# Sharing the int8 rounding of weights between two engines, with a reordered opening and output product split in columns

**Trace summary.** How to read it: one execution, slowest core, us unless ns; L and a number is a source line. 1 busy time by engine, 2 the same in 40 slices (tenths; PEclk the granted TensorE clock), 3 DMA queues, 4 the chain that set the end, 5 groups by cost and what they waited for, 6 DMA issues and landing times.

```text
span 408.9 us, 8226 instructions; the slowest of 8 cores (406.6 to 408.9 us)
## 1 busy us (share of the span) xinstructions
PE 379.1 (93%) x3317; PEld 190.9 (47%) x3317; DVE 289.1 (71%) x460; ACT 256.9 (63%) x390; POOL 222.3 (54%) x261
## 2 busy tenths in 40 slices
PE   5889989999999999999999999899979999999985
PEld 2444723233333333333335556764656666666433
DVE  3779687978797878784015646698978999950454
ACT  2754257876777777768763232536877897998232
POOL 4025034976966577654131385545667888888020
PEclk9998999999999999999999999999999999999989
DMA  7986761011120111210001125410232333201600
GB/s 189 314 169 158 108 187 52 2 52 53 33 72 24 30 53 54 57 46 2 2 3 51 53 73 160 156 28 2 69 94 74 112 99 109 73 0 28 166 0 26
DMA packets 15793, 31.01 MB, mean 76 GB/s; under 512 B 2095, under 2 KB 5449, under 8 KB 15721
## 3 DMA queue, kind: packets, MB, share of 16 engines
q1 hardware_dynamic: 15755, 30.48, 27.0%
HBM read 28.86 MB, written 1.62 MB: 75 GB/s over the span
## 4 chain that ended last, share of the span: by engine, by line
PE 56%; DVE 16%; ACT 15%; DMA 8%; issue 4%; SPq 1%; DVEq 0%; ACTq 0%
PE a_ps L790 10%; ACT a_p L496 8%; PE a_ps L807 7%; PE a_ps L749 5%; PE a_ps L776 5%; DMA a_v<-in_wq 5%; DVE a_mpart L1617 5%; PE a_ps L1759 5%; DMA hT<-in_norm_w 3%; PE a_ps L1775 3%; PE a_ps L831 3%; PE a_ps L811 2%; PE f_ps L1148 2%; PE f_ps L1999 2%; DVE f_wmax L1307 1%
## 5 line engine op out<-in xcount | busy, mean ns | idle before, releaser
L584 DVE TENSOR_REDUCE a_mpart<-a_ps 128x2 f32<-128x1024 f32 x96 | 113.7, 1220 | 18.9 <-PE a_ps L749 17.7
L496 ACT ACTIVATE a_p<-a_ps 128x1024 f32<-128x1024 f32 (+1 forms) x104 | 104.7, 1022 | 32.5 <-PE a_ps L776 30.8
L1477 POOL TENSOR_TENSOR loan<-loan 128x512 f16<-128x512 f32 (+1 forms) x60 | 71.4, 1202 | 25.6 <-ACT loan L1562 25.0
L790 PE MATMUL a_ps<-a_p,a_v 128*32 128x256 f32 (+1 forms) x832 | 66.2, 391 | 0.2 <-ACT a_p L496 0.2
L1759 PE MATMUL a_ps<-a_q,a_k 98*128 98x512 f16 (+1 forms) x180 | 48.9, 379 | 0.2
L1617 DVE TENSOR_REDUCE a_mpart<-a_ps 128x1 f32<-128x512 f32 (+1 forms) x64 | 38.5, 634 | 9.3 <-PE a_ps L1736 8.7
L1561 ACT ACTIVATE loan<-a_ps 128x512 f32<-128x512 f32 (+1 forms) x60 | 36.6, 610 | 12.3 <-PE a_ps L1759 11.6
L1775 PEld LDWEIGHTS a_ps<-a_v,loan 128*128 128x128 f16 (+1 forms) x480 | 36.6, 96 | 15.2 <-ACT a_wo L1551 2.0
L776 PE MATMUL a_ps<-a_q,a_k 64*128 64x512 f16 (+1 forms) x208 | 40.7, 388 | 0.9 <-ACT a_p L496 0.8
L1775 PE MATMUL a_ps<-a_v,loan 128*128 128x194 f16 (+1 forms) x480 | 40.4, 227 | 1.1 <-ACT a_wo L1551 0.6
L749 PE MATMUL a_ps<-a_k,a_q 64*128 64x512 f16 (+1 forms) x224 | 33.8, 334 | 4.2 <-ACT a_p L496 3.2
(11 more groups left out here) (250 smaller groups left out, 619.2 us busy)
## 6 DMA issues: line engine op xcount, KB each, us to landing
a_k<-in_ctxT SPq DMA_DIRECT2D x4, 800.5 KB, 13.5
a_aT<-in_wq SPq DMA_DIRECT2D x12, 256.0 KB, 2.7
a_stage<-in_wo SPq DMA_DIRECT2D x12, 256.0 KB, 2.7
f_raw<-in_Wd SPq DMA_DIRECT2D x4, 688.0 KB, 7.4
f_raw<-in_Wg SPq DMA_DIRECT2D x5, 512.0 KB, 3.6
f_raw<-in_Wu SPq DMA_DIRECT2D x5, 512.0 KB, 3.9
a_v<-in_wq SPq DMA_DIRECT2D x2, 512.0 KB, 13.1
a_v<-in_wo SPq DMA_DIRECT2D x1, 1024.0 KB, 7.1
```

The costliest lines, as they stand in the source:

```text
L496: act.activation(p_buf[0:n, e % NP, :, :], psum[0:n, bank:bank + 2, :], ACT.Exp, scale=float(HD) ** -0.5).then_inc(s_exp, 1)
L584: ins = dve.tensor_reduce(parts[:, :, m], psum[:, bank:bank + 2, 0:ln], AX, ALU.max)
L790: ins = pe.matmul(oT[row:row + VW, :], v_all[0:n, t, s * NG + g, :], p_buf[0:n, e % NP, s, r * QL:(r + 1) * QL], start=t == 0, stop=t == T ...
L1477: pool.tensor_tensor(p16[0:n, buf, 1, :], p32[0:n, buf, :], p16[0:n, buf, 0, :], ALU.subtract).then_inc(s_plo, 1)
```

**Starting point.**

| what | before |
|---|---|
| median of 3 runs | 412.77 us (411.23 to 454.0) |
| the profiled execution, its own time | 410.72 us |
| its span, slowest core (core 6) | 408.9 us; cores 406.6 to 408.9 |
| busy: PE, DVE, ACT, POOL | 93%, 71%, 63%, 54% |
| chain that ended last | PE 56%, DVE 16%, ACT 15%, DMA 8%, issue 4% |

**Computes.**

```python
x = x + L0_xattn(layernorm(x), ctx)
x = x + L0_ffn(layernorm(x))
x = x + L1_xattn(layernorm(x), ctx)      # 16 heads, 4 key heads, head size 96, 1857 keys
x = x + L1_ffn(layernorm(x))

def L1_xattn(latents, context, Wq, Wk, Wv, Wo):
    hidden = concatenate([context, latents], axis=1)
    q, k, v = latents @ Wq.T, hidden @ Wk.T, hidden @ Wv.T
    out = softmax(q k^T / sqrt(96)) v
    return out @ Wo.T

def L1_ffn(x, rmsnorm_weight, Wg, Wu, Wd):   # I = 1376, D = 512
    x = x * rsqrt(mean(x * x) + EPS) * rmsnorm_weight
    q, s = quant(x)                          # s = max|x| / 127 by row, q = clip(round(x / s))
    gate = (q @ quant(Wg).T) * s * wsg       # the weights are rounded by row in the same way
    up = (q @ quant(Wu).T) * s * wsu
    q2, s2 = quant(silu(gate) * up)
    return (q2 @ quant(Wd).T) * s2 * wsd
```

**Change tried.** The maximum of the first int8 group is taken in the opening, ahead of VectorE's first score maximum, and both halves of its rounding are done by GpSimd in the opening. Of every other group VectorE rounds the first half and GpSimd the second; for a group of one tile the halves are halves of its columns. The first of the key products stands ahead of TensorE's wait for the first queries, and VectorE's low part of the last queries stands behind the shift of group 0. The output product is made in two halves of 256 columns in two banks, each with its own addition to x and its own statistics in the attention's end. TensorE's spare matmuls before the last feed-forward are 21 in place of 17.

```diff
--- before.py
+++ after.py
@@ -1201,6 +1201,7 @@
     ROUND = 1.5 * 2.0 ** 23 + BIAS
     NRAW, HB, EVERY = 3, 8, 3
     ROUNDED, TURN, PLACE = 1, 3, 2
+    AHEAD = 1
 
     def __init__(self, nc, stack, norm_w, Wg, Wu, Wd, pool16):
 
@@ -1237,7 +1238,7 @@
         self.wsg, self.wsu = (sb(n, [P, I], F32) for n in ("wsg", "wsu"))
         self.wsd, self.norm_w = (pool16(2 * D).bitcast(F32) for n in range(2))
         self.wmax, self.wscale, self.winv = (sb(n, [P, self.NI], F32) for n in ("wmax", "wscale", "winv"))
-        self.rows = sb("rows", [self.NI, P], F32)
+        self.rows, self.stats = sb("rows", [self.NI, P], F32), sb("stats", [P, 2, 6], F32)
         self.given = norm_w
         self.scale_dram = nc.dram_tensor("f1_scales", (self.NI, P), F32, kind="Internal").ap()
 
@@ -1249,7 +1250,7 @@
         self.s_pad, self.s_step, self.s_wq, self.s_wq1 = (sem(n) for n in ("pad", "scale_step", "wq", "wq_second"))
         self.s_turned, self.s_placed, self.s_flip, self.s_flipped, self.s_scales = (
             sem(n) for n in ("turned", "placed", "flip", "flipped", "scales"))
-        self.steps = 0
+        self.s_stats, self.steps = sem("stats"), 0
 
     def raw_of(self, g):
         G = self.groups[g]
@@ -1297,39 +1298,43 @@
         dve.wait_ge(self.s_step, self.steps)
 
     def on_dve(self, dve, e):
-        if e in self.begins:
-            g = self.begins.index(e)
-            G = self.groups[g]
-            rows, tiles = G["rows"], slice(G["first"], G["first"] + G["n"])
-            if g == 0:
-                dve.wait_ge(self.s_pad, 1 + self.NRAW)
-            dve.wait_ge(self.s_raw[g % self.NRAW], 16 * (g // self.NRAW + 1))
-            self.step(dve, dve.tensor_reduce(self.wmax[0:rows, tiles],
-                                             self.raw_of(g).rearrange("p (t n) -> p t n", t=G["n"]), AX, ALU.max,
-                                             apply_absolute_value=True))
-            self.step(dve, dve.tensor_scalar(self.wscale[0:rows, tiles], self.wmax[0:rows, tiles], 1.0 / self.QMAX,
-                                             self.FLOOR, ALU.mult, ALU.max))
-            self.step(dve, dve.reciprocal(self.winv[0:rows, tiles], self.wscale[0:rows, tiles]))
-        if e - self.ROUNDED in self.begins:
+        if e in self.begins[self.AHEAD:]:
+            self.maximum(dve, self.begins.index(e))
+        if e - self.ROUNDED in self.begins[self.AHEAD:]:
             g = self.begins.index(e - self.ROUNDED)
             self.rounded(dve, g, 0).then_inc(self.s_wq, 1)
 
+    def maximum(self, dve, g):
+        G = self.groups[g]
+        rows, tiles = G["rows"], slice(G["first"], G["first"] + G["n"])
+        if g == 0:
+            dve.wait_ge(self.s_pad, 1 + self.NRAW)
+        dve.wait_ge(self.s_raw[g % self.NRAW], 16 * (g // self.NRAW + 1))
+        self.step(dve, dve.tensor_reduce(self.wmax[0:rows, tiles],
+                                         self.raw_of(g).rearrange("p (t n) -> p t n", t=G["n"]), AX, ALU.max,
+                                         apply_absolute_value=True))
+        self.step(dve, dve.tensor_scalar(self.wscale[0:rows, tiles], self.wmax[0:rows, tiles], 1.0 / self.QMAX,
+                                         self.FLOOR, ALU.mult, ALU.max))
+        self.step(dve, dve.reciprocal(self.winv[0:rows, tiles], self.wscale[0:rows, tiles]))
+
     def rounded(self, eng, g, n):
         G = self.groups[g]
-        part = self.raw_of(g)[:, n * G["width"]:(n + 1) * G["width"]]
-        return eng.tensor_scalar(part, part, self.winv[0:G["rows"], G["first"] + n:G["first"] + n + 1], self.ROUND,
-                                 ALU.mult, ALU.add)
-
-    def in_pairs(self, g):
-
-        return sum(G["n"] == 2 for G in self.groups[:g + 1])
+        half = G["n"] * G["width"] // 2
+        part = self.raw_of(g)[:, n * half:(n + 1) * half]
+        tile = G["first"] + (n if G["n"] == 2 else 0)
+        return eng.tensor_scalar(part, part, self.winv[0:G["rows"], tile:tile + 1], self.ROUND, ALU.mult, ALU.add)
+
+    def ahead_on_pool(self, pool):
+        for g in range(self.AHEAD):
+            pool.wait_ge(self.s_step, 3 * (g + 1))
+            for n in range(2):
+                self.rounded(pool, g, n).then_inc(self.s_wq1, 1)
 
     def on_pool(self, pool, e):
-        if e - self.ROUNDED - 1 in self.begins:
+        if e - self.ROUNDED - 1 in self.begins[self.AHEAD:]:
             g = self.begins.index(e - self.ROUNDED - 1)
-            if self.groups[g]["n"] == 2:
-                pool.wait_ge(self.s_step, 3 * (g + 1))
-                self.rounded(pool, g, 1).then_inc(self.s_wq1, 1)
+            pool.wait_ge(self.s_step, 3 * (g + 1))
+            self.rounded(pool, g, 1).then_inc(self.s_wq1, 1)
 
     def on_act(self, act, e):
         for k, (g, a, m) in enumerate(self.turns):
@@ -1349,8 +1354,8 @@
             if e == self.turn_at[k]:
                 G = self.groups[g]
                 rows = G["rows"]
-                pe.wait_ge(self.s_wq, g + 1)
-                wait(pe, self.s_wq1, self.in_pairs(g))
+                wait(pe, self.s_wq, g + 1 - self.AHEAD)
+                pe.wait_ge(self.s_wq1, g + 1 + self.AHEAD)
                 if k > 0:
                     pe.wait_ge(self.s_placed, k)
                 else:
@@ -1470,6 +1475,7 @@
             side.clear(pool)
 
             wo1.split(pool, range(wo1.IN_FFN, CO))
+            side.ahead_on_pool(pool)
 
             for e in range(NE):
                 n, buf = L.rows(e % T), e % NP
@@ -1654,15 +1660,18 @@
                 dve.wait_ge(s_vhi, t + 1)
                 low([value_piece(t)], L.sv).then_inc(s_vlo, 1)
 
+            for g in range(side.AHEAD):
+                side.maximum(dve, g)
             for k, turn in enumerate(opening[:JOBS]):
                 take([turn])
                 if k == 0:
                     queries(0)
                 if 2 <= k < 2 + L.NKT:
                     keys(k - 2)
-                if k >= 7 and (k - 7) % 3 == 0:
+                if k in (7, 10):
                     queries(1 + (k - 7) // 3)
             shift(0)
+            queries(G - 1)
             for t in range(TT):
                 values(t)
             for e in range(NE):
@@ -1673,9 +1682,12 @@
                 take([turn for turn in plan[e - 1] if turn[0] == "A"])
                 side.on_dve(dve, e)
             take(closing)
-            dve.wait_ge(s_y, 1)
-            dve.scalar_tensor_tensor(x_sb[:, 0, :], psum[:, 0, :], 1.0 / L.so, x_sb[:, 0, :], ALU.mult,
-                                     ALU.add).then_inc(s_done, 1)
+            for h in range(2):
+                cols = x_sb[:, 0, h * D // 2:(h + 1) * D // 2]
+                dve.wait_ge(s_y, h + 1)
+                dve.scalar_tensor_tensor(cols, psum[:, h, 0:D // 2], 1.0 / L.so, cols, ALU.mult, ALU.add).then_inc(s_done, 1)
+                dve.wait_ge(s_done, h + 1)
+                dve.bn_stats(side.stats[:, h, :], cols).then_inc(side.s_stats, 1)
 
         @block.tensor
         def _(pe):
@@ -1780,21 +1792,23 @@
             query_ops = [(g, m, o) for g in range(G) for m in range(QPER) for o in range(len(OPS))]
             each = QPER * len(OPS)
             queries(query_ops[:each])
-            pe.wait_ge(s_qhi, 1)
 
             key_ops = [(m, o) for m in range(L.NKT) for o in range(len(OPS))]
             rest, per = query_ops[each:], len(OPS)
+            keys(key_ops[:per])
+            pe.wait_ge(s_qhi, 1)
             pe.wait_ge(late.s_low, len(late.tiles))
-            spread = L.NKT + len(rest) // per
+            spread = L.NKT - 1 + len(rest) // per
             for k, turn in enumerate(opening[:JOBS]):
                 if k == OF_CONTEXT:
 
                     pe.wait_ge(s_klo, L.NKT)
                 take_turn(turn)
-                if k < L.NKT:
-                    keys(key_ops[k * per:(k + 1) * per])
+                if k < L.NKT - 1:
+                    keys(key_ops[(k + 1) * per:(k + 2) * per])
                 elif k < spread:
-                    queries(rest[(k - L.NKT) * per:(k - L.NKT + 1) * per])
+                    at = (k - L.NKT + 1) * per
+                    queries(rest[at:at + per])
                 else:
                     values(0, OPS[len(OPS) * (k - spread) // (JOBS - spread):len(OPS) * (k + 1 - spread) // (JOBS - spread)])
             values(1, OPS)
@@ -1826,20 +1840,22 @@
 
             ops = [(c, wp, xp) for c in range(CO) for wp, xp in PASSES]
 
-            def project(a0, b0):
+            def project(h, a0, b0):
                 for o in range(a0, b0):
                     c, wp, xp = ops[o]
                     if xp == 0 and wp == 0 and c % QPER == 0:
                         pe.wait_ge(s_alo, c // QPER + 1)
-                    ins = pe.matmul(psum[:, 0, :], aT[:, xp, c, :], woT[:, wp, c, :], start=o == 0,
-                                    stop=o == len(ops) - 1)
+                    ins = pe.matmul(psum[:, h, 0:D // 2], aT[:, xp, c, :], woT[:, wp, c, h * D // 2:(h + 1) * D // 2],
```

(17 more changed lines are left out.)

**After the run.** The kernel needs nearly the same time, 0.44% less.

Timed beside the kernel before on one chip, the changed kernel takes 409.2 us in the median and the kernel before 411.0 us: a ratio of 0.9956 with a 95% interval of 0.9938 to 0.9974, or 1.8 us less (1.1 to 2.5). The profiled execution took 409.2 us, with a span of 407.4 us on its slowest core. First the page of the slowest core (core 5): its span, the granted clock in tenths over 40 slices, and the chain that ended last.

The account below looks back on a forecast made before the run. VectorE was taken to set the pace in the second opening and first loop group. Savings of 1.2 + 1.0 + 0.7 + 0.9 = 3.8 us would turn 412.8 into 409.0 us, range 406.5 to 411.8.

Parts of the forecast that it names:

- the opening: Second opening: first group's maximum fits VectorE's idle time, last queries' low part overlaps the shift; 1.2 us saved.
- the end: Attention's end: splitting the output product takes 0.69 us of statistics off the path; 0.7 us saved.
- the first group: First loop group: VectorE sheds weight work, so the 1.61 us wait for the next group's shift can come back; counted 1.0 us.
- the clock: Gate product: TensorE's clock may stay at its upper level, worth up to 1.3 us; counted 0.9 us.
- The reason given for it: Gate product: four more spare matmuls and a shorter gap may keep TensorE's clock up; counted 0.9 us.
- the shorter gap: Around the transposes before the gate product: less TensorE idling, with four more spare matmuls, may hold the clock; together 0.9 us.
- VectorE alone sets its pace: Second opening: VectorE, busy 13.28 of 14 us, sets the pace; basis of the 1.2 us saving.
- the 5 counted: First loop group: VectorE loses one maximum, one rounding of 1.26 us and half of three more, some 5 us.
- The rival of the forecast: First loop group: full GpSimd delays low parts and slows VectorE's small operations; 414 us; no separate chance given.
- the estimate of 1.2: First loop group: GpSimd's time for half a group's rounding, at its existing rate; about 3.6 us gained in all.
- Later groups hardly change: Loop groups after the first: hardly any change in time, no term counted.
- The claim that the statistics waited for the transfer of the norm weights: Attention's end: statistics waited for the norm weights' broadcast, not the product; splitting cannot bring that transfer forward.
- all 0.69 us of statistics leave the path: Attention's end: with the product split, the 0.69 us of statistics leave the path, counted as 0.7 us.

**Why the direction was right and the size was not.**

The forecast was 3.8 us less than before; the change gave 1.8 us (0.44%, interval 0.26% to 0.62%). The forecast time, 409.0 us, lies beside the measured 409.2 only because the kernel before, first timed at 412.8, was measured at 411.0 beside the changed one; that the two agree is luck. The terms of the opening and of the end were counted too high, that of the first group nearly right, a loss in the later groups was left out, and the clock, which carried most of the result, was counted low and given too narrow a reason.

**The main cause is the clock of TensorE in the gate product of the last feed-forward.** In the kernel before it falls there to its lower level on some cores (5 of 8 in one trace, 2 of 8 in a second), and the stretch from the first gate matmul to the end then takes 17.6 us instead of 16.0. In the changed kernel it took 16.0 us on all 8 cores, and so it did in five variants: none of 48 cores fell, where 7 of 16 had. All other stages of the second attention and the feed-forward behind it are together only 0.13 us shorter. The forecast counted 0.9 us for this, as a chance, and a fall at 1.3 us at most, where one cost 1.6; what remains of the 1.8 us after the other stages is 1.7 (1.0 to 2.4). Over the timed runs the mean granted clock was 0.995 before and 0.998 after, and the mean span of a core 407.0 and 405.6 us, with the runs of before beside the variants. A clock higher by 0.003 over 407 us is about 1.2 us (an estimate from these two numbers), and with the 0.13 us of the other stages that is nearly all of the 1.4 us by which the mean core got shorter. The falls in the first attention, which the change does not touch, are no rival: they come as often without it, 7 on 16 cores of the kernel before and 25 on the 48 others. How often the fall came in exactly this place in the timed runs is not seen, since only the profiled executions show where: 1.6 us on 7 of 16 cores is 0.7 us for a mean core, and the kernel's time is that of its slowest. So that the clock carries most of the gain is shown, and its exact share of it stays open. A second place may add to it: on 2 of the 32 cores whose TensorE waited 1.61 us for the shift of the second group, the clock fell right behind that wait and the group took 1.0 us more; with the wait at 0.58 us none of 32 did. Two falls are too few to decide it.

**The reason given for it was incomplete.** I expected four more spare matmuls to keep the clock up. With only 17 in the changed kernel it stayed up as well, and the time was 409.3 us. With 21 in the kernel before it stayed up too, but the total fell by an uncertain 0.9 us (ratio 0.9979, 0.9956 to 1.0001). In the traces either part is enough: the split output product shortens TensorE's wait ahead of the transposes from 1.13 to 0.69 us, the four matmuls fill it to 0.27. The forecast named the shorter gap as a helper; the split product alone, put into the kernel before, gave 409.0 us beside 410.8 (ratio 0.9951, 0.9932 to 0.9969), all of the gain of the whole change.

The kernel before held its clock on 9 of 16 cores with idle times as long or longer, so the gap makes a fall likely and does not decide it. The page "TensorE: Matmul & The Clock Gate" of the Trainium skill says in its part on the clock gate that the activity window is free-running, so that the same kernel shows a different number of slow matmuls from run to run. The traces agree: of the same kernel, 5 of 8 cores had slow gate matmuls in one execution and 2 of 8 in the next.

**The opening: 1.2 us forecast, 0.27 us measured.** The step that failed was that VectorE alone sets its pace. Its part came out as said: from its first score maximum to the shift it took 17.49 us instead of 19.18. But TensorE then took the shift 1.49 us after it was ready instead of 0.14, because the value products and five spare matmuls (1.24 us) stand ahead of it in its order. The window read for the forecast showed TensorE 13.09 of 14 us busy beside VectorE's 13.28, and that was passed over. With these five matmuls taken out the first scores came 0.89 us earlier and the kernel took 407.6 us.

**The first group: 1.0 us forecast, 0.83 measured.** The size came out nearly as said, the steps only in part. TensorE's wait for the shift of the second group went from 1.61 to 0.58 us, and 0.60 us of waiting for GpSimd's half of a rounding came in ahead of it, as the timeline of core 0 of the changed kernel shows:

```profile
297.03 0.61 PE L1366 MATMUL a_ps<-id,f_raw 128*128 128x128 f16 x8 [0.60 <-POOL f_raw L1325]
...
298.22 0.38 PE L1753 MATMUL a_ps<-id,a_mm 128*2 128x128 f16 x4 [0.58 <-DVE a_mm L1633]
```

All idle time of TensorE in this group went from 2.06 to 1.59 us; the other 0.36 us lies in pieces that the profile shows as busy, and was not traced. VectorE lost 3.6 us of weight work and not the 5 counted: the maximum and the whole rounding that left gave 1.6 and 1.3 us, but the three halved roundings took 1.36, 0.57 and 0.58 us in place of 1.37, 0.93 and 0.94, the first of them nothing less.

The rival of the forecast had GpSimd full. It did not fill, though it took two halves of 1.10 and 1.11 us into this group, close to the estimate of 1.2 (the third, behind the shift, took 0.84). Its 13 low parts took 15.0 us together in place of 16.5, on every core: before, three of them started beside a whole rounding of VectorE and took 1.78, 1.50 and 1.64 us, where the others took about 1.15; after, all took 1.15 to 1.17. The second of the three in the slowest core before, with the part behind it:

```profile
290.25 1.37 DVE L1320 TENSOR_SCALAR f_raw<-f_raw,f_winv 128x1376 f32<-128x1376 f32 x1
291.14 2.61 POOL L1477 TENSOR_TENSOR loan<-loan 128x512 f16<-128x512 f32 x2 [0.25 <-ACT loan L1562]
```

and the same place in the slowest core after:

```profile
288.50 1.36 DVE L1325 TENSOR_SCALAR f_raw<-f_raw,f_winv 128x688 f32<-128x688 f32 x1
289.46 1.10 POOL L1325 TENSOR_SCALAR f_raw<-f_raw,f_winv 128x688 f32<-128x688 f32 x1
290.53 2.27 POOL L1483 TENSOR_TENSOR loan<-loan 128x512 f16<-128x512 f32 x2
```

So GpSimd paid for 2.2 us of new work with 1.5 us that it no longer lost beside VectorE's roundings. No experiment isolated this.

**"Later groups hardly change" was wrong by 1.32 us**, and this gave back the 1.10 us won before. The third group took 25.49 us in place of 24.42, because GpSimd's new half of a 96-row group, and the work behind it, ran beside two VectorE operations (0.78 and 1.42 us in place of 0.53 and 0.56). With the 96-row groups rounded whole by VectorE the group took 24.41 us again, and the kernel 408.0 us. This is the contention that the forecast put into its rival for the first group; it came in the third, and on the changed kernel's slowest core in the second group as well, which took 1.04 us longer there with two operations of 1.00 and 1.40 us. The page "SBUF — State Buffer" of the Trainium skill, section "Who interferes with whom", says that GpSimd and VectorE share a port pair to SBUF, the on-chip memory, as an exclusive lock, that a VectorE operation with both inputs in SBUF contends with a GpSimd operation that reads SBUF, and that the order of issue decides which of them waits. The trace agrees: the operation of 0.56 us alone took 1.42 us when it began 0.15 us behind one of GpSimd. The other 0.25 us, in the second group, come at TensorE's transposes of the last Wd group: they start at 304.50, where GpSimd's half of the rounding runs from 303.56 to 304.40. No experiment isolated that one.

**The end: 0.7 us forecast, 0.38 measured.** The claim that the statistics waited for the transfer of the norm weights was read from the slowest core, and held on two cores of eight only; on the others they followed the addition. The step that failed is that all 0.69 us of statistics leave the path. They are now two halves of 0.43 us, of which the second stays on the path, and the product in 72 matmuls of 256 columns takes 8.35 us in place of 8.26 in 36 of 512. What the forecast did not count, and the split gave too, is the addition: behind the product 0.42 us of it remain on the path in place of 0.69.

**What to carry to other kernels.**

When a long wait of the matmul engine is shortened, look at the clock behind it as well as at the wait, on all cores and in more than one trace. When an engine that sets the pace gets faster, read what stands in the next engine's order ahead of the result: spare matmuls put in to fill an old wait can become the new one. Before giving work to GpSimd, look at which two-input VectorE operations come next, and not only at GpSimd's free time: half a microsecond of help cost more than a microsecond two operations later. And look at what the two engines already lose to each other, since part of that may come back when the work moves.

**What the runs showed of the hardware.**

The lower clock came and went with idle times of 1.13 to 1.40 and 0.69 us around 0.40 us of transposes (7 of 16 cores), and never with 0.69 and 0.69 us (0 of 16 in the two kernels with 17 spare matmuls and the split) nor with less. Each fall cost 1.6 us. VectorE's shift operation on 4 elements a row took 0.17 us in the opening, where GpSimd idled, and 1.07 to 1.11 us in the loop beside it. Beside a whole rounding of VectorE, a low part on GpSimd took up to 1.78 us in place of 1.15.
